# A macaron block on one core: the mix stage's weights are loaded in the first routing, its assignment and mix additions change places, expert weights are issued first

## The chip, the cores and the metric

The kernel runs on one core of a Trainium2 chip. The metric is the device time of one execution in microseconds (us). Every engine runs a stream of instructions of its own, in the written order: TensorE (PE in the profile, its weight loads PEld), VectorE (DVE), ScalarE (ACT), GpSimd (POOL) and SyncE (SP, which here only starts transfers). Semaphores tie the streams together. Transfers (DMAs) go through 16 DMA engines that all queues share.

## The reference

x holds 8 sequences of 1024 tokens of width 256, so 8192 tokens. Three sublayers follow each other, each on a layer-normalised input, and each adds to x:

```python
x = x + 0.5 * ffn(layernorm(x), router, w1, b1, w2, b2)     # 16 experts, top 2
x = x + attn(layernorm(x), maa_*, Wr, Wk, Wv, Wo, gate_*, decay_*, u, ln_g, ln_b)
x = x + 0.5 * ffn(layernorm(x), router, w1, b1, w2, b2)
```

The ffn routes each token to its two best experts of 16. Each expert has room for 1280 tokens; a token's place in its expert is the running count of the tokens that came before it, and one that finds no room is dropped. The kept ones are scaled by the softmax of the two logits, renormalised. An expert is 256 to 1024, GELU, 1024 to 256.

The attn is a linear recurrence with decay (RWKV6). For each token it mixes the normalised row with the one before, in five ways (w, k, v, r, g) whose weights depend on the data; it forms r, k, v, a gate and a decay; per head of 64 it runs S = w S + k v with y = r (S + u k v); it normalises y per head with gain ln_g and shift ln_b, multiplies by the gate, and applies Wo.

## The kernel before, in words

Six stages run one behind the other, with a barrier of all engines between two of them, so that nothing of one stage overlaps the next: `constants` (iotas, ones, the triangle of ones called `before`), `route a`, `experts a`, `mix_and_route`, which also does the second routing, and `experts b`.

*route* (L128 to L430) takes 16 groups of 512 tokens, four tiles of 128, through a software pipeline. VectorE normalises, picks the top two (`choose`), counts, and computes each token's slot, gate values and row (`assign`); POOL writes the rows to their slots with indirect DMAs of 128 rows each, eight for a group (L424, 128 in all). SP loads x, and at the end copies x into the accumulator `acc_a`, in pieces.

*experts* (L432 to L856) goes two experts at a time through 8 rounds. At the stage's start SP issues, in this order: the eight gathers of the first block of x (`load`, L553; 64 KB each), the first two weight pieces (`weights`, L542; 512 KB each), a small table of tails, the next two weight pieces. ScalarE casts each weight piece to a high part (L678), VectorE forms the low part (L777), then transposes the gathered x (L789) and splits it (L793, L795); TensorE's first product (L617) needs both. From then on two weight buffers are reloaded as they come free.

*mix_and_route* (L859 to L2022) works in groups of 512 tokens, 16 in all (NG), in steps s from -2 to 18. Each step holds pieces of up to six groups, written out by hand in one order per engine (VectorE L1384 to L1440, POOL L1538 to L1565, TensorE L1952 to L2022): X = s+2 is normalised and transposed, F = s+1 is mixed and projected, L = s goes through the recurrence, K = s-1 gets its output, R = s-2 is routed (logits, `choose`, prefix), Z = s-3 is assigned and scattered.

The recurrence of a group is a scan over 8 levels. On level n TensorE multiplies RP (the r rows) by KS (the k rows) into PP, VectorE copies the entries that the level's mask allows into A (`keep`, L1223), and multiplies half of RP (`decay_right`, L1236) and half of KS (`decay_left`, L1247) by the decay over the level's span (together `factors`, L1236 and L1247), which the next level's product needs. So TensorE and VectorE pass the levels to each other, with other work written between.

The names that matter below: `mix_in` (VectorE L1193) writes `tmp`, `mix_add` (POOL L1472) adds it to the row and gives `xf`, the operand of the products with Wr (L1890) and its kin. A group has ten of them; 8 and 9 are the last, and the product with Wr needs them. `gate` is POOL's product L1514 of Y with the gate. `choose(R)` is VectorE's top two, from the logits (L1302) over `dif` (L1313) to the counts `cnt` (L1325). Behind it come the sum over the group's four tiles, `sumc` (L1329), and the running total `seen` (L1333). TensorE's prefix (L1945 to L1949) sums counts into each token's position by five kinds of product: `before` times the counts; ones times the counts of tile 0, 1 and 2, for the later tiles; ones times `seen`. `assign(Z)` (VectorE L1347 to L1377) turns positions into slots and rows, with `den` (L1354) and the slot indices `sidx` (L1358) on the way; POOL's `scatter(Z, ...)` (L1525) writes the rows to `slots_b`, four indirect DMAs before the gate and four behind it.

At this stage's start SP issues three groups of x, then the 26 weight loads of the stage, then a fourth group and the clears of the slots. TensorE waits for all 26 before its first instruction, ScalarE and POOL before step -1. In step -2 VectorE also builds the level masks (`masks`, L1152 to L1165, 44 small operations on integers) and takes the mean out of Wv (`centre_wv`, L1170 to L1174).

## Time and profile before

| | us |
|---|---|
| median of 3 runs | 3165.88 (3165.73 to 3168.65) |
| profiled execution, its time | 3170.44 |
| profiled execution, its span | 3168.7 |
| TensorE busy | 2797.7 (88%) |
| VectorE busy | 2007.0 (63%) |
| ScalarE busy | 1567.9 (49%) |
| POOL busy | 1263.5 (40%) |

The span is what the trace covers, from the first instruction to the last; the execution's own time is a little longer. Busy shares are means over stages with different limits: the first routing ends near 261, the first expert stage runs from 268.9, the mix stage from 1208.7, the last expert stage from 2219.1. Four lines of the page's picture of the span:

```profile
PE   6353999999999994899999998975799999999997
...
POOL 2552232222322223456676767744122323223233
PEclk9999999999999996999999999965899999999998
DMA  9824454444545427201111101101554444544444
```

Each digit is the busy share in one of 40 equal slices of 79.2 us, in tenths, 9 being 90% or more; PEclk is TensorE's granted clock, in tenths of full speed. Counted from 1, slices 5 to 15 lie in the first expert stage, 17 to 28 in the mix stage, 30 to 40 in the last expert stage. In a timeline row the bracket at the end gives how long the engine had been idle before that instruction, and what ended it. Times in the trace count from the start of the span.

### The profile page before, as it was taken

The numbers are of one execution on the slowest core, as the hardware profiler recorded it, in microseconds if no ns is written. First come the engines' busy times: TensorE is split into PE (matmuls) and PEld (weight loads), VectorE is DVE, ScalarE is ACT, GpSimd is POOL, SyncE is SP. The second block draws the span as 40 slices with busy tenths as digits, with TensorE's granted clock in tenths as the row PEclk, the third lists the DMA queues.
The fourth block names the chain that finished last, engine by engine and source line by source line (L and its number), as shares of the span: only waits on it lengthen the run. The fifth ranks groups of instructions, "written<-read, shape, count | busy, mean of one in ns | idle before, by whom it ended". The sixth has DMA issues, their size and how long they took to land. (4 is left out here: it accounts for less than half of the span.)

```text
span 3168.7 us, 63544 instructions
## 1 busy us (share of the span) xinstructions
PE 2797.7 (88%) x22016; PEld 2269.5 (72%) x22016; DVE 2007.0 (63%) x4585; ACT 1567.9 (49%) x2717; POOL 1263.5 (40%) x1072
## 2 busy tenths in 40 slices
PE   6353999999999994899999998975799999999997
PEld 6343888888888882566666666664688888888886
DVE  5353666666666653678888888853566666666664
ACT  5232665666666652344444443421465656656563
POOL 2552232222322223456676767744122323223233
PEclk9999999999999996999999999965899999999998
DMA  9824454444545427201111101101554444544444
GB/s 341 283 73 106 86 94 79 88 87 85 94 78 89 87 28 251 81 15 42 35 49 35 49 32 39 39 29 45 114 96 87 84 79 87 95 86 83 80 74 146
DMA packets 540965, 281.28 MB, mean 89 GB/s; under 512 B 397591, under 2 KB 503131, under 8 KB 540480
## 3 DMA queue, kind: packets, MB, share of 16 engines
q1 hardware_dynamic: 482848, 203.20, 25.5%
q0 software_dynamic: 57888, 75.16, 13.8%
q8 instruction: 128, 2.10, 0.3%
q14 instruction: 101, 0.83, 0.1%
HBM read 150.83 MB, written 146.41 MB: 94 GB/s over the span
## 5 line engine op out<-in xcount | busy, mean ns | idle before, releaser
L719 POOL DMA_INDIRECT acc_a<-ae_ob,ae_to x160 | 259.8, 1624 | 679.8 <-ACT ae_ob L672 614.3
L719 POOL DMA_INDIRECT acc_b<-be_ob,be_to x150 | 242.9, 1619 | 643.4 <-ACT be_ob L672 592.0
L690 ACT ACTIVATE be_h<-be_pH,b 128x512 f32<-128x512 f32 (+1 forms) x384 | 236.6, 616 | 362.2 <-PE be_pH L617 335.9
L690 ACT ACTIVATE ae_h<-ae_pH,b 128x512 f32<-128x512 f32 (+1 forms) x384 | 236.6, 616 | 344.8 <-PE ae_pH L617 325.7
L1472 POOL TENSOR_TENSOR m_xf<-m_tmp,m_xT 128x512 f32<-128x512 f32 x160 | 181.2, 1159 | 120.8 <-DVE m_tmp L1193 120.7
L1525 POOL DMA_INDIRECT slots_b<-m_row,m_sidx x128 | 152.9, 1194 | 84.2 <-issue 84.2
L1767 PEld LDWEIGHTS m_PP<-m_RP,m_KS 64*64 64x64 f32 x6656 | 121.1, 139 | 88.6 <-issue 87.5
L424 POOL DMA_INDIRECT slots_a<-ar_row,ar_sidx x128 | 125.5, 981 | 133.1 <-issue 117.3
L1767 PE MATMUL m_PP<-m_RP,m_KS 64*64 64x64 f32 x6656 | 135.7, 226 | 37.8 <-DVE m_A L1223 36.7
L1236 DVE TENSOR_TENSOR m_RP<-m_RP,m_tot 128x512 f32<-128x512 f32 x96 | 95.5, 995 | 81.0 <-PE m_PP L1767 80.9
L1193 DVE SCALAR_TENSOR_TENSOR m_tmp<-m_B,m_ch,m_xx 128x512 f32<-128x512 f32 x160 | 111.9, 740 | 47.4 <-PE m_B L1857 37.5
L617 PE MATMUL ae_pH<-ae_xT0h,ae_w_0h 128*128 128x512 f32 (+1 forms) x256 | 87.9, 343 | 56.3 <-DVE ae_xT0l L795 54.1
L644 PE MATMUL be_pO<-be_w,be_hT3h 128*128 128x512 f32 x320 | 118.5, 400 | 4.7 <-DVE be_hT3l L812 4.6
L617 PE MATMUL be_pH<-be_xT0h,be_w_0h 128*128 128x512 f32 (+1 forms) x256 | 88.5, 346 | 38.2 <-DVE be_xT0l L795 33.8
L644 PE MATMUL be_pO<-be_w,be_hT0h 128*128 128x512 f32 x320 | 118.7, 401 | 1.4 <-DVE be_hT0l L812 1.2
L644 PE MATMUL ae_pO<-ae_w,ae_hT0h 128*128 128x512 f32 x320 | 118.5, 401 | 1.5 <-DVE ae_hT0l L812 1.3
L644 PE MATMUL be_pO<-be_w,be_hT1h 128*128 128x512 f32 x320 | 117.3, 397 | 1.4 <-DVE be_hT1l L812 1.3
L644 PE MATMUL ae_pO<-ae_w,ae_hT3h 128*128 128x512 f32 x320 | 117.1, 396 | 0.1
L644 PE MATMUL ae_pO<-ae_w,ae_hT1h 128*128 128x512 f32 x320 | 117.1, 396 | 0.0
L644 PE MATMUL be_pO<-be_w,be_hT2h 128*128 128x512 f32 x320 | 117.1, 396 | 0.0
L644 PE MATMUL ae_pO<-ae_w,ae_hT2h 128*128 128x512 f32 x320 | 117.0, 396 | 0.0
L812 DVE TENSOR_TENSOR ae_hT0l<-ae_h,ae_hT0h 128x512 fp32r<-128x512 f32 (+1 forms) x96 | 57.8, 603 | 90.1 <-ACT ae_hT0h L690 90.1
(340 smaller groups left out, 9054.3 us busy)
## 6 DMA issues: line engine op xcount, KB each, us to landing
ae_stage<-in_w SPq DMA_DIRECT2D x64, 512.0 KB, 3.4
be_stage<-in_w SPq DMA_DIRECT2D x64, 512.0 KB, 3.4
slots_a<-empty SPq DMA_DIRECT2D x5, 4160.0 KB, 25.3
slots_b<-empty SPq DMA_DIRECT2D x5, 4160.0 KB, 31.5
ae_xq<-slots_a SPq DMA_DIRECT2D x256, 64.0 KB
be_xq<-slots_b SPq DMA_DIRECT2D x256, 64.0 KB
ar_xin<-in_x SPq DMA_DIRECT2D x16, 512.0 KB, 10.5
m_xin<-acc_a SPq DMA_DIRECT2D x16, 512.0 KB, 5.0
```

The lines of the kernel that those rows point to most:

```text
L424: pool.indirect_dma_start(S.slots[tag][:, :], bass.IndirectOffsetOnAxis(ap=sidx[u][:, q, k:k + 1], axis=0), row[u][:, q, :], None, bounds_ ...
L617: t = pe.matmul(pH[c % 2][:, 0:SIZES[b]], w1[u][a][:, k, f * P:(f + 1) * P], xT[(u * BLOCKS + b) % 2][z][:, k, 0:SIZES[b]], start=(n == 0) ...
L644: pe.matmul(to[:, q % 2, :], hT[s][HI][:, ts], w2[u][:, f, :, :].rearrange("p s d -> p (s d)"), start=(f == 0), stop=(f == FC - 1), skip_g ...
L690: t = act.activation(dst[:, 0:SIZES[b]], pH[c % 2][:, 0:SIZES[b]], ACT.Gelu, bias=S.b1[:, bass.ds(i * (2 * FC) + (u * FC + f), 1)])
L719: pool.indirect_dma_start(S.acc[tag][:, :], bass.IndirectOffsetOnAxis(ap=to[m][:, q:q + 1], axis=0), ob[m][:, q, :], None, bounds_check=T ...
L812: dve.tensor_tensor(hT[s][LO][:, 0:SIZES[b]], h32[c % 2][:, 0:SIZES[b]], hT[s][HI][:, 0:SIZES[b]], ALU.subtract).then_inc(h_split, 1)
L1193: drains(dve.scalar_tensor_tensor(out=tmp[m % TMP][:, :], in0=bank(f"M{m}", g)[:, :], scalar=ch[:, 1 + f, k:k + 1], in1=xx[:, k, :], op0=A ...
L1236: dve.tensor_tensor(rp[:, :, 1, :], rp[:, :, 1, :], pieces(l)[:, :, 0:1].to_broadcast([P, DC * GT >> (l + 1), 1 << l]), ALU.mult).then_inc ...
L1472: pool.tensor_tensor(xf[f][:, k, :], tmp[m % TMP][:, :], xT[g % 2][:, k, 1:GT + 1], ALU.add).then_inc(mixed, 1)
L1525: pool.indirect_dma_start(S.slots["b"][:, :], bass.IndirectOffsetOnAxis(ap=sidx[w][:, q, k:k + 1], axis=0), row[w][:, q, :], None, bounds_ ...
L1767: t = pe.matmul(PP[c * N:c * N + N, h, to], ks[rows, r, ts], rp[rows, r, ss], start=True, stop=True, skip_group_check=True)
```

## The change

Four things change.

1. The 26 weight loads of the mix stage, the masks and the centring of Wv leave that stage. The tables live in a new class `MixTables`, for all of the stages up to the mix. SP issues the loads in the first routing, behind the loads of x and ahead of the copies into the accumulators; VectorE builds masks and centres Wv there behind the last `assign`; the two iotas go into `constants`. In the mix stage the waits for all of these go.
2. In both expert stages SP issues the first two weight pieces ahead of the first gathers of x, and only four of the eight gathers; the other four (the second half of the width) are issued by ScalarE, as its first instructions.
3. The mix stage's prefix becomes two kinds of product: `before` times the counts, and ones times `run`, the running count ahead of each of the four tiles. VectorE keeps `run`: three dependent additions ahead of the prefix, and one behind them for the next group, in place of the reduction to `sumc` and the addition to `seen`.
4. In each step VectorE's `assign(Z)` comes behind `factors(L, 3)` and `keep(L, 4)`, not ahead of them; POOL's mix additions 8 and 9 come ahead of its first four scatters, not behind them.

```diff
@@ route, SP @@
+                for dst, src in S.mix.loads:
+                    sp.dma_start(dst, src).then_inc(weights_loaded, 16)
                 n = T // KEEPS
...
@@ route, VectorE, behind the last step @@
+                masks()
+                centre_wv()
...
@@ experts, SP @@
-                load(0, 0, 0)
                 for k in range(2):
                     weights(0, 0, k)
+                load(0, 0, 0, (0,))
                 load_tails(0, 0)
...
@@ experts, ScalarE @@
+                for j in range(QUADS):
+                    cs = slice(P + j * BLK, P + j * BLK + BLK)
+                    act.dma_start(xq[0][j * BLK:(j + 1) * BLK, 1, :].rearrange("i (n d) -> i n d", d=BLK),
+                                  x_d[0][:, 0:FULL // BLK, cs]).then_inc(xq_loaded[0], 16)
                 for k in range(4):
                     weights_high(0, 0, k)
...
@@ mix_and_route, SP @@
-                for g in range(3):
+                for g in range(4):
                     load(g)
-                for dst, src in loads:
-                    sp.dma_start(dst, src).then_inc(weights_loaded, 16)
-                load(3)
...
@@ mix_and_route, VectorE, choose @@
+                    dve.wait_ge(counts_ready, g + 1)
+                    for j in range(GQ - 1):
+                        ins = dve.tensor_tensor(run[u][:, j + 1, :], run[u][:, j, :], cnt[u][:, j, :], ALU.add)
+                        if j < GQ - 2:
+                            c(ins)
+                            c.settle()
+                    ins.then_inc(run_ready, 1)
                     if g + 1 < NG:
-                        dve.wait_ge(counts_ready, g + 1)
-                        c(dve.tensor_reduce(sumc[:, :], cnt[u][:, :, :].rearrange("p q e -> p e q"), AX.X, ALU.add))
+                        dve.wait_ge(run_ready, g + 2)
+                        filled(dve, "C", g - 1)
+                        c(dve.tensor_tensor(run[1 - u][:, 0, :], run[u][:, GQ - 1, :], cnt[u][:, GQ - 1, :], ALU.add))
                         c.settle()
-                        filled(dve, "C", g - 1)
-                        dve.wait_ge(seen_ready, g + 1)
-                        dve.tensor_tensor(seen[1 - u][:, :], seen[u][:, :], sumc[:, :],
-                                          ALU.add).then_inc(seen_ready, 1)
...
@@ mix_and_route, VectorE, a step @@
                     if live(F):
                         clamp(F, 1)
+                    factors(L, 3)
+                    keep(L, 4)
                     if live(Z):
                         assign(Z)
-                    factors(L, 3)
-                    keep(L, 4)
                     if live(F):
                         for m in range(8, 10):
                             mix_in(F, m)
...
@@ mix_and_route, POOL, a step @@
-                    if live(Z):
-                        scatter(Z, (0, 1))
                     if live(F):
                         for m in range(8, 10):
                             mix_add(F, m)
+                    if live(Z):
+                        scatter(Z, (0, 1))
                     if live(K):
                         gate(K)
                         root_spread(K)
...
@@ mix_and_route, TensorE @@
                 def prefix(g):
                     u = g % 2
-                    pe.wait_ge(counts_ready, g + 1)
-                    pe.wait_ge(seen_ready, g + 1)
+                    pe.wait_ge(run_ready, g + 2)
                     b = fill("C", g)[:, 0:GQ * E].rearrange("p (q e) -> p q e", e=E)
                     pe.matmul(b, S.before[:, :], cnt[u][:, :, :], start=True, stop=False)
-                    for j in range(GQ - 1):
-                        pe.matmul(b[:, j + 1:, :], S.ones[:, :],
-                                  cnt[u][:, j:j + 1, :].to_broadcast([P, GQ - 1 - j, E]), start=False, stop=False)
-                    fills_up(pe.matmul(b, S.ones[:, :], seen[u][:, :].unsqueeze(1).to_broadcast([P, GQ, E]),
-                                       start=False, stop=True), "C", g)
+                    fills_up(pe.matmul(b, S.ones[:, :], run[u][:, :, :], start=False, stop=True), "C", g)
...
     for s in STEPS:
-                    if s == -2:
-                        pe.wait_ge(weights_loaded, 16 * len(loads))
```

VectorE, one step of the mix loop, before: from the last decay of the clamp (`m_wl`) through the start of the assignment (`m_pos` to `m_sidx`) and its end (`m_row`) to the level-3 factors (the two of shape 128x64x8) and the copy into `m_A`.

```order
L1201 TENSOR_SCALAR m_wl<-m_B,m_ch 128x512
L1347 TENSOR_REDUCE m_pos<-m_pex 128x8
L1349 TENSOR_SCALAR m_over<-m_pos 128x8
L1350 SCALAR_TENSOR_TENSOR m_slot<-m_ef,m_pos 128x8
L1352 TENSOR_SCALAR m_kept<-m_pos 128x8
L1354 TENSOR_SCALAR m_den<-m_ex 128x4
L1358 TENSOR_TENSOR m_sidx<-m_slot,m_over 128x8
...
L1377 TENSOR_TENSOR m_row<-m_gt 128x4
L1236 TENSOR_TENSOR m_RP<-m_RP,m_tot 128x64x8
L1247 TENSOR_TENSOR m_KS<-m_KS,m_tot 128x64x8
L1223 COPY_PREDICATED m_A<-m_lev,m_PP 128x64x8
L1193 SCALAR_TENSOR_TENSOR m_tmp<-m_B,m_ch,m_xx 128x512 x2
```

The same stretch now:

```order
L1183 TENSOR_SCALAR m_wl<-m_B,m_ch 128x512
L1217 TENSOR_TENSOR m_RP<-m_RP,m_tot 128x64x8
L1228 TENSOR_TENSOR m_KS<-m_KS,m_tot 128x64x8
L1204 COPY_PREDICATED m_A<-m_lev,m_PP 128x64x8
L1332 TENSOR_REDUCE m_pos<-m_pex 128x8
L1334 TENSOR_SCALAR m_over<-m_pos 128x8
L1335 SCALAR_TENSOR_TENSOR m_slot<-m_ef,m_pos 128x8
L1337 TENSOR_SCALAR m_kept<-m_pos 128x8
L1339 TENSOR_SCALAR m_den<-m_ex 128x4
L1343 TENSOR_TENSOR m_sidx<-m_slot,m_over 128x8
...
L1362 TENSOR_TENSOR m_row<-m_gt 128x4
L1175 SCALAR_TENSOR_TENSOR m_tmp<-m_B,m_ch,m_xx 128x512 x2
```

The 16 instructions of the assignment moved behind the three of level 3; both stay ahead of the two `tmp` that POOL's mix additions 8 and 9 wait for.

POOL, the same step, before: the shift and scale by ln_b and ln_g (`m_KR`, `m_G`), the four scatters, the mix additions (`m_xf`), the gate (`m_Y`) and a small spread.

```order
L1503 TENSOR_TENSOR m_KR<-m_G,m_ln_b 128x1024
L1507 TENSOR_TENSOR m_G<-m_G,m_ln_g 128x1024
L1525 DMA slots_b<-m_row,m_sidx 20480x260 x4
L1472 TENSOR_TENSOR m_xf<-m_tmp,m_xT 128x512 x2
L1514 TENSOR_TENSOR m_Y<-m_Y,m_G 128x1024
L1495 TENSOR_TENSOR m_rvar<-m_mvar,m_minus_half 128x16
```

The same stretch now:

```order
L1486 TENSOR_TENSOR m_KR<-m_G,m_ln_b 128x1024
L1490 TENSOR_TENSOR m_G<-m_G,m_ln_g 128x1024
L1455 TENSOR_TENSOR m_xf<-m_tmp,m_xT 128x512 x2
L1508 DMA slots_b<-m_row,m_sidx 20480x260 x4
L1497 TENSOR_TENSOR m_Y<-m_Y,m_G 128x1024
L1478 TENSOR_TENSOR m_rvar<-m_mvar,m_minus_half 128x16
```

The two additions and the four scatters changed places; the gate stands behind both in either order.

SP at the start of the first expert stage, before: the gathers of x (`ae_xq`), weight pieces (`ae_stage`), the table of tails.

```order
L553 DMA ae_xq<-slots_a 32x16x32 x8
L542 DMA ae_stage<-in_w 128x1024 x2
L559 DMA ae_tails<-slots_a 128x10x4
L542 DMA ae_stage<-in_w 128x4x256 x2
L553 DMA ae_xq<-slots_a 32x16x32 x8
```

The same place now:

```order
L582 DMA ae_stage<-in_w 128x1024 x2
L593 DMA ae_xq<-slots_a 32x16x32 x4
L599 DMA ae_tails<-slots_a 128x10x4
L582 DMA ae_stage<-in_w 128x4x256 x2
L593 DMA ae_xq<-slots_a 32x16x32 x8
```

The first two weight pieces stand ahead of the gathers, of which SP keeps four; the other four are ScalarE's first transfers.

## Rows read from the trace of the kernel before

**Rows 1.** Timeline, mix stage's start (start, us, engine, line, operation, [idle before]).
```profile
1217.09 2.08 ACT L1590 ACTIVATE m_KR<-m_xin,m_shift,m_rstd 128x256 f32<-128x256 f32 x4 [20.60 <-POOL m_shift L1482]
...
1222.02 0.22 DVE L1165 TENSOR_TENSOR m_diag<-m_tmp 128x64 int32<-128x64 int32 x1
...
1228.78 1.97 PE L1775 MATMUL m_PT<-ident,m_KR 128*128 128x128 f32 x8 [34.77 <-DMA m_ln_b<-in_ln_b]
```

**Rows 2.** Timeline, start of the first expert stage, all engines.
```profile
268.93 4.06 SPq L553 DMA_DIRECT2D ae_xq<-slots_a  x8
...
277.20 1.04 ACT L678 CAST ae_w_0h<-ae_stage 128x1024 fp32r<-128x1024 f32 x1 [51.20 <-DMA ae_stage<-in_w]
...
281.05 0.70 DVE L789 STREAM_TRANSPOSE ae_x<-ae_xq 128x512 f32<-128x512 f32 x1
...
285.13 0.79 PE L617 MATMUL ae_pH<-ae_xT0h,ae_w_0h 128*128 128x512 f32 x1 [54.05 <-DVE ae_xT0l L795]
...
297.39 0.50 PE L617 MATMUL ae_pH<-ae_xT0h,ae_w_0h 128*128 128x512 f32 x1 [0.76 <-ACT ae_hT2h L690]
```

**Rows 3.** Windows, 1 us there (engines' busy shares, clock, DMA share, GB/s).
```profile
278.00:279.00 1.00, 0.00 (x0) 0.00 (x0) 0.72 (x1) 0.42 (x2) 0.00 (x0) 1.00 0.21 6
```

**Rows 4.** Timeline, start of the last expert stage, all engines.
```profile
2219.14 4.08 SPq L553 DMA_DIRECT2D be_xq<-slots_b  x8
...
2230.66 0.70 DVE L789 STREAM_TRANSPOSE be_x<-be_xq 128x512 f32<-128x512 f32 x1
...
2248.84 0.80 PE L617 MATMUL be_pH<-be_xT0h,be_w_0h 128*128 128x512 f32 x1 [2.59 <-ACT be_hT2h L690]
```

**Rows 5.** Timeline of TensorE, two successive steps of the mix loop.
```profile
1576.62 3.70 PE L1890 MATMUL m_B<-m_xf,m_Wr 128*128 128x512 f32 x8 [1.03 <-POOL m_xf L1472]
...
1584.58 0.79 PE L1947 MATMUL m_B<-m_cnt,ones 128*128 128x48 f32 x6
...
1586.77 1.15 PE L1767 MATMUL m_PP<-m_RP,m_KS 64*64 64x64 f32 x32 [1.12 <-DVE m_A L1223]
...
1631.24 3.70 PE L1890 MATMUL m_B<-m_xf,m_Wr 128*128 128x512 f32 x8 [1.05 <-POOL m_xf L1472]
```

**Rows 6.** Timeline of VectorE, one of these steps.
```profile
1561.43 2.34 DVE L1354 TENSOR_SCALAR m_den<-m_ex 128x4 f32<-128x4 f32 x1
1563.81 2.28 DVE L1358 TENSOR_TENSOR m_sidx<-m_slot,m_over 128x8 uint32<-128x8 f32 x1
...
1575.65 3.77 DVE L1236 TENSOR_TENSOR m_RP<-m_RP,m_tot 128x512 f32<-128x512 f32 x1 [2.10 <-PE m_PP L1767]
...
1583.38 0.14 DVE L1313 TENSOR_TENSOR m_dif<-m_top 128x4 f32<-128x4 f32 x1
...
1584.29 0.26 DVE L1329 TENSOR_REDUCE m_sumc<-m_cnt 128x16 f32<-128x64 f32 x1
...
1584.69 0.69 DVE L1236 TENSOR_TENSOR m_RP<-m_RP,m_tot 128x512 f32<-128x512 f32 x1
```

**Rows 7.** Timeline of POOL, the same step.
```profile
1568.50 1.32 POOL L1525 DMA_INDIRECT slots_b<-m_row,m_sidx  x1 [2.44 <-issue]
...
1574.40 2.16 POOL L1472 TENSOR_TENSOR m_xf<-m_tmp,m_xT 128x512 f32<-128x512 f32 x2
1576.50 2.37 POOL L1514 TENSOR_TENSOR m_Y<-m_Y,m_G 128x1024 f32<-128x1024 f32 x1
```

**Rows 8.** Windows of 18.2 us, same part of two successive steps.
```profile
1503.00:1521.20 18.20, 17.50 (x196) 15.26 (x189) 14.72 (x28) 7.79 (x12) 11.56 (x8) 0.81 0.09 31
1557.60:1575.80 18.20, 17.44 (x298) 15.14 (x290) 15.52 (x30) 9.22 (x15) 11.10 (x8) 1.00 0.09 31
```

**Rows 9.** Timeline of VectorE and POOL, end of the first routing.
```profile
242.82 0.17 DVE L303 TENSOR_TENSOR ar_sidx<-ar_slot,ar_over 128x8 uint32<-128x8 f32 x1 [1.06 <-DVE ar_den L298]
...
246.20 0.15 DVE L322 TENSOR_TENSOR ar_row<-ar_gt 128x4 f32<-128x4 f32 x1
...
260.21 0.98 POOL L424 DMA_INDIRECT slots_a<-ar_row,ar_sidx  x1 [0.30 <-issue]
```

More of the change, by code:

```diff
@@ L945, in mix_and_route @@
         cnt = [sb(f"cnt{u}", [P, GQ, E]) for u in range(2)]
-        sumc = sb("sumc", [P, E])
-        seen = [sb(f"seen{u}", [P, E]) for u in range(2)]
+        run = [sb(f"run{u}", [P, GQ, E]) for u in range(2)]
         pex = sb("pex", [P, GQ * TOPK, E])
```

175 lines of the change are left out of this document (89 added, 86 removed).

## The prediction

> **What bounds the kernel now.** I read four views, in this order. The timeline of all engines at the two kinds of stage starts first: there nothing overlaps, so a wait is span. In the mix stage the first TensorE instruction starts at 1228.78 and had been idle 34.77 us; what ended that is the load of ln_b, the last of the 26 weight loads which SP issues behind three x loads [rows 1]. Its operand, the normalised group, was there at 1217.09 + 2.08 = 1219.17, so 9.6 us of the wait belong to the weights alone. In the first expert stage SP issues eight x gathers for 4.06 us before the first weight; ScalarE starts on the weight at 277.20, the first transpose comes at 281.05, 12.1 us after the stage began, TensorE at 285.13, after 16.2 [rows 2]. By then the DMA engines had long been done: their share is 0.21 in the slice after 278, so they fell idle near 278.2, and I put the last gather at 278.4 [rows 3]. The last expert stage has the same start: its first transpose comes 11.5 us after its first issue [rows 4].
>
> Third, one step of the mix loop, VectorE beside POOL. Steps from 5 on take 1631.24 - 1576.62 = 54.62 us from one Wr product to the next, and TensorE waits there 1.03 us for POOL's last mix additions and 1.12 us ahead of level 7 for VectorE [rows 5]. VectorE is not short of work but held: the decay multiplication of level 4 takes 3.77 us in place of some 0.6, and it ends 0.55 us after POOL's gate product ends (1576.50 + 2.37 = 1578.87), which followed the mix additions without a gap [rows 6, 7]. The tiny den of the assignment, four elements a partition, takes 2.34 us, as long as one of POOL's 1024-element products [rows 6]. Fourth, the granted clock: in the stretch 1503.0 to 1521.2 it is 0.81 on average, that is (1 - 0.81) x 18.2 / 0.5 = 6.9 us at 1.2 GHz, though TensorE had been busy; the same part of the next step is at 1.00, 2.4 GHz [rows 8].
>
> **Part 1, mix weights and masks leave the mix stage.** The first product then waits for its operand: 1219.2 in place of 1228.8, -9.6 us [rows 1]. Behind it everything follows on that product, so it shifts whole. SP's five clears of the slots now start earlier by the issue of the 26 loads, behind x loads that are issued ahead of them; I see nothing late next. The clock at the start can shift by a few us either way; I take -9.5, bounds -6 and -11.
>
> What it costs in the first routing: 26 loads join SP's queue behind the x loads, ahead of the copies into the accumulators, and nobody in that stage but the last VectorE work waits for them. The masks and the centring stand behind the last assignment, which ends at 246.4, while POOL scatters until 260.21 + 0.98 = 261.2 [rows 9]. Run free, that is 44 operations of some 0.2 us [rows 1], two of the 0.69 us that 512 elements take [rows 6] and a small one: 10 us at most, and it hides. But beside the scatter VectorE's dependent steps wait: 1.06 us ahead of one of them [rows 9]. The moved code has 23 such waits; at 1.06 each it would need 10 + 24 = 34 us. In the 15 us to 261.2 that does 44% of it, 5 to 6 us remain, and 266.8 is still ahead of the 268.93 at which SP starts the next stage [rows 2], by 2.1 us. I take +0.5, bounds 0 and +5 (the barrier may need more than those 2.1, and the loads' own traffic may push the scatters).
>
> **Part 2, expert weights first, half of the first gathers issued by ScalarE.** The weights' issue comes 273.03 - 268.93 = 4.1 us earlier, so the weight work of ScalarE and VectorE ends near 277. The transposes then wait for the gathers: the same bytes, landed by 278.4 if the DMA engines take as long as now [rows 3]. First transpose 278.4 in place of 281.05: -2.65, which I take since the bytes are the same; -4.1 if the two queues overlap better. Next is the second expert's weights, whose first load ScalarE awaits; TensorE stood 0.76 us behind that in the first stage [rows 2] and 2.59 in the last [rows 4]. Their issue moves up with the end of the first weight splits, some 4 us, TensorE's need by 2.7: 1.3 of the wait goes. So -2.7 - 0.7 = -3.4 for the first stage, -2.5 - 1.3 = -3.8 for the last. Bounds for both together: 0 (the gathers, now shared by two queues, hold the weights back until 278) and -12.
>
> In a sentence apart: the Trainium skill, page DMA: Bandwidth & Descriptors, section Issuing engines are not separate DMA queues, says that transfers from ScalarE and SP share the same 16 engines, so the second issuer saves issue time alone; by that rule it would be the small end, -2.65, and not -4.1. No row here has gathers issued by ScalarE to try it on.
>
> **Part 3, prefix in two products.** Each step loses three of five product groups, 0.79 us for six instructions [rows 5], on an engine that then waits for VectorE anyway. VectorE has four dependent adds of about 0.2 us where a reduction and an add took 0.40 (1584.29 to the multiplication behind them at 1584.69; the first starts in [rows 6]): +0.4 us. The first product now needs the third add, 0.6 later than the counts. In a full-clock step this costs 0.4; where TensorE is late it gives up to 0.6 back. At the end of the stage, two steps with nothing else, -0.5 in all.
>
> **Part 4, assignment and mix additions reordered.** 13 steps (3 to 15) have it. Followed in the step of rows 6 and 7: the decay and mask of level 3 need not wait behind the assignment; den and its neighbour sidx run when POOL has finished its two products, so den's hold of 2.3 us and a like one of sidx (2.28) go and the assignment takes about 2.4. The tmp of mix 8 is then ready near 1571, and POOL adds at 1571.1 to 1573.3 in place of 1574.40 to 1576.56 [rows 7]. The Wr wait of 1.03 goes [rows 5]. Then come the four scatters, 5.9 us (1568.50 to 1574.40 now, rows 7), until about 1579.4, and only then the gate, 1579.4 to 1581.8 in place of 1576.50 to 1578.87. Level 4's multiplication now finds POOL in the scatters and is not held: everything behind it comes 3.0 us earlier, so dif is reached at 1583.38 - 3.0 = 1580.4 [rows 6]. That is inside the moved gate, and dif reads two operands in SBUF as the held multiplication did. It waits until 1581.8: 1.5 us gained of 3.0, 1.1 after part 3. If the gate starts 0.3 earlier it catches the operation ahead of choose and 0.2 is left; 1.4 if later. I take 0.8.
>
> In a step with the 6.9 us at 1.2 GHz TensorE brings level 5 some 3.4 us later. Before, the gate was over by then. Now level 4's multiplication starts near 1579.1 and the gate begins in the middle of it or of its partner: between 0.7 and 2.4 us lost on the way to level 7. I take 1.5.
>
> The rule behind this is in the Trainium skill, page SBUF — State Buffer, section Who interferes with whom: a VectorE instruction with two SBUF inputs and a GpSimd instruction that reads SBUF exclude each other for the whole instruction, and the one that issues second waits. The 3.77 us of rows 6 agree. By it the hold is not removed by the reordering but given to whichever two-input operation meets the gate next, and all of part 3's adds are of that kind; that is the last rival below.
>
> How many of the 13 steps will have a slow stretch is not to be read off: before, the step of the first window had one and the next had none [rows 8], and from there on I found the steps alike; a new step length may put them elsewhere against the clock's changes. With 8 full and 5 slow: -6.4 + 7.5 = +1.1. Bounds: 13 x -1.4 = -18, 13 x 2.4 = +31.
>
> **Sum.** -9.5 + 0.5 - 3.4 - 3.8 - 0.5 + 1.1 = -15.6. The profiled execution took 3170.44 (span 3168.7 and 1.7 around it), so 3154.8 for it; it stands 4.6 above the median 3165.88 of three runs, from which the forecast is 3150.3 us.
>
> **Rivals.** (a) The mix loop gains as the stage starts do: the gate falls behind dif, or slow stretches stay with two steps. Full-clock steps at -1.4: 11 x -1.4 + 2 x 0.7 = -14; total -16.7 - 14 = -31, 3135. For it: the equal steps at full clock before. Against it: dif and gate meet by my count. Chance 0.15.
> (b) The work moved into the first routing comes out there: 34 us of VectorE beside the scatter and the loads' traffic, at +5 or more, and gathers on two queues give nothing at the expert starts. -9.5 + 5 - 0.5 + 1.1 = -3.9, 3162, which is no change. For it: the 1.06 us waits [rows 9]. Against it: 7.7 us between the last scatter and the next stage [rows 2, 9]. Chance 0.15.
> (c) Slower: the gate, which now stands behind four scatters, holds the way to level 7 in nearly each step, 2.4 us in each of 13, +31 against -16.7: 3180. It decides from 16.7 / 13 = 1.3 us a step on. For it: the held operations of rows 6 and the slow-clock reckoning; against it: in a full-clock step the old order had a hold of 3.2 at the same place. Chance 0.08.
> The change as written does what it says: no product is left waiting on the weights in the mix stage, so that rival gets nothing.
>
> **How the numbers follow.** Forecast 0.62 with its own range 3142 to 3159; (a) 0.15, (b) 0.15, (c) 0.08. The range to hold eight in ten takes most of (a) and (b): 3133 to 3163. What a measurement of this kernel tells from no change is 0.2%, 6.3 us. Faster: 0.62 + 0.15 and a little of (b), 0.79; same 0.13; slower 0.08.
>
> **What would show it.** The first transpose of the mix stage 2.1 us after ScalarE begins its four normalising operations, idle before it ended by them, not by a DMA: part 1. First expert transposes at their stage's start plus 9.5 and 9.0 us, where 12.1 and 11.5 stand now: part 2. No Wr wait on POOL, den at 0.2 us, the hold of over 2 us moved to dif or to level 4 in slow-clock steps, level 7's wait still there, step length between 53.2 and 56.5: parts 3 and 4. SP's first expert issue later than 270 would show (b); a step length of 56 in most steps would show (c) and make the forecast wrong.

## The result, and the profile after

The changed kernel takes 3213.9 us (median of 7 runs, 3208.7 to 3220.5), the kernel before 3168.1 (8 runs, 3165.7 to 3170.3): a ratio of 1.0146, interval 1.0135 to 1.0158. It is 46 us slower, where 15.6 us faster were forecast, and outside the stated range. The profiled execution took 3214.2 us, its span is 3212.5.

The stages' times, read from SP's first transfers of each stage and from the first and last Wr product of the mix loop, in the two profiled executions:

| us | before | after | difference |
|---|---|---|---|
| first routing | 268.9 | 269.8 | +0.9 |
| first expert stage | 939.7 | 934.8 | -4.9 |
| mix stage to its first Wr product | 60.8 | 50.8 | -10.1 |
| first to last Wr product (15 steps) | 797.7 | 852.1 | +54.3 |
| from there to the last expert stage | 151.9 | 157.7 | +5.8 |
| last expert stage | 949.6 | 947.3 | -2.2 |

So parts 1 and 2 gained 16.3 us, and the mix loop lost 60. The stage starts first. Timeline of after, all engines, start of the mix stage and of both expert stages:

```profile
1204.62 2.04 SPq L1124 DMA_DIRECT2D m_xin<-acc_a  x4
...
1213.16 2.07 ACT L1569 ACTIVATE m_KR<-m_xin,m_shift,m_rstd 128x256 f32<-128x256 f32 x4 [20.74 <-POOL m_shift L1465]
...
1215.29 1.11 PE L1752 MATMUL m_PT<-ident,m_KR 128*128 128x128 f32 x4 [25.34 <-ACT m_KR L1569]
...
269.78 0.82 SPq L582 DMA_DIRECT2D ae_stage<-in_w  x2
269.79 2.16 ACTq L747 DMA_DIRECT2D ae_xq<-slots_a  x4
...
277.24 0.71 DVE L833 STREAM_TRANSPOSE ae_x<-ae_xq 128x512 f32<-128x512 f32 x1 [0.18 <-DMA ae_xq<-slots_a]
...
2265.15 0.82 SPq L582 DMA_DIRECT2D be_stage<-in_w  x2
...
2274.39 0.71 DVE L833 STREAM_TRANSPOSE be_x<-be_xq 128x512 f32<-128x512 f32 x1 [0.97 <-DMA be_xq<-slots_b]
```

TensorE's first instruction now follows ScalarE's normalised rows (2.13 us after 1213.16) and no DMA; it stands 10.7 us behind the stage's first transfer, where it stood 20.1 behind it (1228.78 [rows 1], the stage from 1208.7). The first transposes come 7.5 and 9.2 us after their stage's start, where 12.1 and 11.5 stood [rows 2, 4].

Then the loop. Windows over the eleven steps from the fourth to the fifteenth Wr product, before and after (busy us of PE, PEld, DVE, ACT, POOL, then the granted clock):

```profile
1414.03:2013.52 599.49, 555.18 (x8084) 386.09 (x8079) 512.68 (x1113) 256.10 (x402) 415.16 (x403) 0.99 0.12 40
```

```profile
1396.83:2050.74 653.91, 589.26 (x8018) 406.48 (x8012) 472.76 (x1134) 254.09 (x402) 413.20 (x403) 0.93 0.11 37
```

VectorE is busy 40 us less: most of the held time is gone. And TensorE has lost (1 - 0.93) x 653.9 = 46 us to the low clock where it lost 6; half the length of the low stretches themselves, added up, gives 44 and 7. One step of after; first the timeline of TensorE:

```profile
1554.88 1.16 PE L1744 MATMUL m_PP<-m_RP,m_KS 64*64 64x64 f32 x64
...
1561.31 5.38 PE L1884 MATMUL m_B<-m_Wv,m_xf 128*128 128x256 f32 x16
1566.62 1.15 PE L1744 MATMUL m_PP<-m_RP,m_KS 64*64 64x64 f32 x49
1568.17 0.35 PE L1744 MATMUL m_PP<-m_RP,m_KS 64*64 64x64 f32 x6 [0.40 <-issue]
1568.94 0.35 PE L1744 MATMUL m_PP<-m_RP,m_KS 64*64 64x64 f32 x5 [0.42 <-issue]
1569.68 0.34 PE L1744 MATMUL m_PP<-m_RP,m_KS 64*64 64x64 f32 x4 [0.40 <-issue]
1569.95 3.70 PE L1867 MATMUL m_B<-m_xf,m_Wr 128*128 128x512 f32 x8
...
1578.17 0.43 PE L1919 MATMUL m_B<-m_cnt,before 128*128 128x64 f32 x2 [1.08 <-DVE m_run L1310]
...
1580.50 1.15 PE L1744 MATMUL m_PP<-m_RP,m_KS 64*64 64x64 f32 x32 [1.67 <-DVE m_A L1204]
```

The same step, POOL's timeline:

```profile
1561.25 3.12 POOL L1455 TENSOR_TENSOR m_xf<-m_tmp,m_xT 128x512 f32<-128x512 f32 x2 [4.88 <-DVE m_tmp L1175]
1564.54 1.34 POOL L1508 DMA_INDIRECT slots_b<-m_row,m_sidx  x1 [0.17 <-issue]
...
1569.73 2.36 POOL L1497 TENSOR_TENSOR m_Y<-m_Y,m_G 128x1024 f32<-128x1024 f32 x1
```

And VectorE's:

```profile
1556.12 0.80 DVE L1217 TENSOR_TENSOR m_RP<-m_RP,m_tot 128x512 f32<-128x512 f32 x1 [4.80 <-PE m_PP L1744]
...
1558.58 0.16 DVE L1339 TENSOR_SCALAR m_den<-m_ex 128x4 f32<-128x4 f32 x1
...
1570.69 1.97 DVE L1217 TENSOR_TENSOR m_RP<-m_RP,m_tot 128x512 f32<-128x512 f32 x1 [5.11 <-PE m_PP L1744]
...
1577.52 0.59 DVE L1310 TENSOR_TENSOR m_run<-m_run,m_cnt 128x16 f32<-128x16 f32 x3
```

A window inside the V product (the last three figures are the granted clock, the DMA share and GB/s):

```profile
1562.00:1565.60 3.60, 3.60 (x10) 2.86 (x10) 3.54 (x3) 0.59 (x1) 3.43 (x3) 0.53 0.01 2
```

Four things are to be seen. The V product (L1884) takes 5.38 us, where it takes 3.7 at full clock: the granted clock was 0.53 in its middle, so nearly all of that window ran at 1.2 GHz. Level 5's product, 1.16 us when it runs through, comes in four pieces with gaps of 0.4 us that the trace puts down to no engine, while POOL's scatters run (1564.54 to 1569.7): 3.33 us from its start to Wr. den takes 0.16 us where it took 2.34 [rows 6], but VectorE idled 4.80 us ahead of the level-3 factors. And TensorE waits 1.08 us for the third addition of `run` and 1.67 ahead of level 7, where it waited 1.12 for level 7 [rows 5].

Level 5 comes in pieces in eight of the eleven steps. In the other three it begins 0.4 us behind the first scatter and is recorded as running through. One of these, all engines:

```profile
1683.62 1.47 PE L1744 MATMUL m_PP<-m_RP,m_KS 64*64 64x64 f32 x64
...
1687.43 0.98 POOL L1508 DMA_INDIRECT slots_b<-m_row,m_sidx  x1 [0.30 <-issue]
...
1688.46 2.88 DVE L1217 TENSOR_TENSOR m_RP<-m_RP,m_tot 128x512 f32<-128x512 f32 x1 [4.20 <-issue]
1689.30 0.59 ACT L1626 COPY m_RP<-m_B 128x512 f32<-128x512 f32 x1 [4.98 <-remote]
```

Here VectorE's level-4 factors begin 3.4 us after level 5's product (1685.1), as the last scatter ends; in before they begin within 0.1 us of it. ScalarE's copy of the product with Wr begins 4.3 us behind Wr's start (1685.03), where it begins 2.1 behind it in before. Whether these engines or TensorE's signals to them are late, the trace does not tell. Level 6 starts 7.7 us behind Wr's start in these three steps, 4.2 in the full-clock steps of before.

### The profile page after: what moved, and what is told of

Its sections match the earlier page's. It is cut to its first block and busy times, and to the rows that moved or that the text cites. A ratio compares the mean times of both kernels' runs of the same rounds, so it can differ in the third digit from the quotient of the medians.

```text
span 3212.5 us, 63383 instructions
## 1 busy us (share of the span) xinstructions
PE 2829.8 (88%) x21920; PEld 2286.5 (71%) x21920; DVE 1970.9 (61%) x4618; ACT 1567.1 (49%) x2717; POOL 1261.3 (39%) x1072
## 5 line engine op out<-in xcount | busy, mean ns | idle before, releaser
L1455 POOL TENSOR_TENSOR m_xf<-m_tmp,m_xT 128x512 f32<-128x512 f32 x160 | 191.9, 1224 | 201.5 <-DVE m_tmp L1175 201.5
L1744 PEld LDWEIGHTS m_PP<-m_RP,m_KS 64*64 64x64 f32 x6656 | 131.0, 143 | 115.6 <-issue 114.0
L1744 PE MATMUL m_PP<-m_RP,m_KS 64*64 64x64 f32 x6656 | 149.0, 230 | 62.5 <-DVE m_A L1204 53.4
L1217 DVE TENSOR_TENSOR m_RP<-m_RP,m_tot 128x512 f32<-128x512 f32 x96 | 88.9, 926 | 175.2 <-PE m_PP L1744 148.6
L1508 POOL DMA_INDIRECT slots_b<-m_row,m_sidx x128 | 137.3, 1073 | 64.5 <-issue 64.5
## 6 DMA issues: line engine op xcount, KB each, us to landing
ar_xin<-in_x SPq DMA_DIRECT2D x16, 512.0 KB, 10.1
```

Of the source, the lines that this page charges most:

```text
L1217: dve.tensor_tensor(rp[:, :, 1, :], rp[:, :, 1, :], pieces(l)[:, :, 0:1].to_broadcast([P, DC * GT >> (l + 1), 1 << l]), ALU.mult).then_inc ...
L1455: pool.tensor_tensor(xf[f][:, k, :], tmp[m % TMP][:, :], xT[g % 2][:, k, 1:GT + 1], ALU.add).then_inc(mixed, 1)
L1508: pool.indirect_dma_start(S.slots["b"][:, :], bass.IndirectOffsetOnAxis(ap=sidx[w][:, q, k:k + 1], axis=0), row[w][:, q, :], None, bounds_ ...
L1744: t = pe.matmul(PP[c * N:c * N + N, h, to], ks[rows, r, ts], rp[rows, r, ss], start=True, stop=True, skip_group_check=True)
```

## Experiments

All kernels of the experiments carry parts 1 and 2; what else each has stands with it. Each ratio is to the runs of before on the same chip; differences between kernels of different sessions are those of their medians, with 4 to 10 us of play. "Falls" are the times at which the granted clock goes to 1.2 GHz between the third and the last Wr product, counted in windows of 0.4 us; "ahead" are those up to 12 us ahead of a Wr product's start, "behind" those up to 21 us behind one. The step is the mean from the fourth to the fifteenth Wr product. Steps and falls are those of the one profiled execution.

| kernel | us | ratio to before, interval | step | falls ahead + behind |
|---|---|---|---|---|
| before | 3168.1 | 1 | 54.5 | 4 + 0 |
| starts_only (parts 1, 2) | 3151.8 | 0.9946, 0.9930 to 0.9963 | 54.7 | 6 + 1 |
| no_reorder (1, 2, 3) | 3179.0 | 1.0035, 1.0020 to 1.0051 | 55.9 | 9 + 5 |
| no_prefix (1, 2, 4) | 3193.8 | 1.0069, 1.0052 to 1.0086 | 58.0 | 9 + 5 |
| after (1 to 4) | 3213.9 | 1.0146, 1.0135 to 1.0158 | 59.4 | 10 + 11 |
| assign_only (1, 2, half of 4) | 3186.6 | 1.0050, 1.0033 to 1.0067 | 57.2 | 12 + 8 |
| pool_only (1, 2, other half of 4) | 3184.1 | 1.0055, 1.0035 to 1.0075 | 57.6 | 12 + 10 |

### Undoing the parts

no_reorder undoes part 4, no_prefix part 3 (the prefix's lines in the diff of the change, reversed), starts_only both. assign_only has the old prefix and undoes POOL's half of part 4. no_reorder against after, VectorE and POOL; assign_only has the second hunk only:

```diff
+                    if live(Z):
+                        assign(Z)
                     factors(L, 3)
                     keep(L, 4)
-                    if live(Z):
-                        assign(Z)
...
+                    if live(Z):
+                        scatter(Z, (0, 1))
                     if live(F):
                         for m in range(8, 10):
                             mix_add(F, m)
-                    if live(Z):
-                        scatter(Z, (0, 1))
```

> Parts 1 and 2 alone: the mix weights and masks in the first routing, the expert weights first; prefix and order of the mix loop as before. The trace after shows -16.3 us in the stage starts and routing (first routing +0.85, first expert stage -4.9, mix start to its first Wr product -10.1, last expert stage -2.2) and +60 in the rest of the mix stage. Theory A (the new order of the mix loop is the loss) and theory B (the prefix is the loss) both expect 3152 +- 3 and mix steps of 54.6 us. Theory C (the shifted start puts the steps otherwise against the clock's changes) expects slow-clock stretches in most steps here too, and over 3180.

> Parts 1, 2 and 4: after with the old five-product prefix. Theory A (the order: scatters fall beside TensorE's level 5, whose products then come in pieces with gaps of 0.4 us, the gate falls on level 4's multiplication, TensorE idles and its clock falls) expects 3195 to 3215. Theory B (the prefix: three products fewer and a wait for the third addition leave TensorE idle ahead of level 7, and its clock falls) expects about 3145 to 3155.

> Parts 1, 2 and 3: after with the order of the mix loop as before. Theory A expects 3150 +- 6 and steps of some 55 us at full clock, no 0.4 us gaps in level 5. Theory B expects 3190 to 3215 with slow-clock stretches in most steps.

> Parts 1 and 2, and of part 4 the assignment's move alone: POOL still scatters ahead of mix additions 8 and 9. The rows are then ready near the end of POOL's two products, so the scatters should start some 4 us earlier than before, beside TensorE's longer products and not beside level 5, and the gate should be over before level 4's multiplication. If the loss is the scatters' place (theory A), this has none: 3135 to 3152, steps of 53.5 to 54.6. If the loss is the assignment's move itself (two factors ahead of it, rows later), 3170 or more.

starts_only takes 3151.8 us, as theories A and B had it and as the prediction's own sum for parts 1 and 2 (-16.2): theory C falls. It is the fastest kernel of this study, 0.54% ahead of before. But neither A nor B holds alone: the prefix adds 27.2 us by itself (no_reorder), the reordering 42.1 (no_prefix), both 62.2. And the assignment's move, which should have been the harmless half, adds 34.8. POOL's half alone adds 32.4 (pool_only, below), so the two halves of part 4 do not add up to its 42.1.

What the slower ones share is the clock. Two windows of no_reorder, ahead of a fall and in it:

```profile
1612.50:1617.60 5.10, 5.01 (x112) 4.08 (x110) 4.89 (x15) 1.85 (x4) 2.69 (x2) 1.00 0.00 0
1617.60:1624.40 6.80, 6.80 (x24) 5.90 (x24) 3.82 (x5) 0.81 (x2) 5.88 (x6) 0.50 0.23 81
```

What TensorE did there, by its timeline:

```profile
1612.55 1.16 PE L1744 MATMUL m_PP<-m_RP,m_KS 64*64 64x64 f32 x64
1613.65 2.00 PE L1806 MATMUL m_B<-m_St,m_RP 64*128 64x64 f32 x32
1615.58 1.50 PE L1844 MATMUL m_B<-m_lorag,m_maa_w2r 32*128 32x256 f32 x8
1617.00 3.08 PE L1911 MATMUL m_B<-rwT,m_ygT 128*128 128x16 f32 x16
1619.92 5.92 PE L1884 MATMUL m_B<-m_Wv,m_xf 128*128 128x256 f32 x16
```

TensorE was busy 5.01 of the 5.10 us before the clock fell, but with products on a part of the array or of 16 and 64 columns. The Trainium skill (TensorE: Matmul & The Clock Gate, What's actually happening) has the clock gated by how busy the engine has lately been; here it fell behind a stretch that is 98% busy in the profile, so the profile's busy share alone does not foretell a fall. The other place is behind Wr, where TensorE waits for VectorE ahead of level 7: in after, PE was busy 0.23 of the 1.90 us from 1578.6.

### The step's length, the narrow products, and POOL's half

starts_extra2 lengthens the step of starts_only by 0.44 us of wide products; order_old_extra7 lengthens no_reorder's by 1.55; order_old_logits_late moves the narrow logits behind V; pool_only is the other half of part 4.

```diff
 def project(g, name, w, f):            # starts_extra2: 1 + 1; order_old_extra7: 4 + 3
+    for j in range(EXTRA[a] if name == "K" else 0):
+        pe.matmul(b[:, 0:D], w[:, 0, 0:P], xf[f][:, 0, 0:D], start=True, stop=True)
...
-if live(R): logits(R)                  # order_old_logits_late
 if live(F): values(F)
+if live(R): logits(R)
```

> Parts 1 and 2 alone, with two extra 128x256 products (0.44 us) a step ahead of the K projection, whose result is overwritten. So far: the step that no slow-clock stretch disturbs is 54.61 us before and 53.04 with the new prefix, so parts 3 and 4 do shorten it, but with them most steps contain slow stretches (1.7 to 8.5 us lost a step), with the old step next to none. Theory D: the clock falls at a beat of its own, and only where TensorE has just waited or done narrow products; a step of 54.6 meets the same harmless places each time, any other length drifts over the two places that are sensitive (ahead of Wr; levels 6 and 7). It expects slow stretches in many steps here and 3165 or more. Theory E: what a step contains decides, not its length. It expects steps of 55.0 at full clock and 3152 + 13 x 0.44 = 3158 +- 3.

> Parts 1, 2 and 3 (no_reorder, 3179) with seven extra 128x256 products (1.55 us) a step ahead of the K projection, overwritten: an undisturbed step becomes 53.04 + 1.55 = 54.6. Theory D expects fewer slow stretches than in no_reorder and a faster kernel though it does more work: 3150 to 3168. Theory E expects the same stretches and 3179 + 13 x 1.55 = 3199.

> Parts 1, 2 and 3, and TensorE does the router's logits (16 narrow products of 16 columns) behind the V projection, not ahead of it, so that the run of narrow products ahead of V is 2 us shorter and broken by the wide ones. If the slow stretches ahead of Wr are owed to that run of narrow products (part of D), they become fewer: 3140 to 3165. If they are owed to the beat alone, 3179 as in no_reorder.

> Parts 1 and 2 and of part 4 POOL's order alone: mix additions 8 and 9 ahead of the first four scatters, the assignment where it was. The additions wait for their tmp, 1571, so the scatters start some 5 us later than before and the gate with them: it should hold level 4's or 5's factors. If POOL's order is the larger half of part 4's loss, 3175 to 3195, with 0.4 us gaps in level 5; if the assignment's move is, 3150 to 3165.

starts_extra2: 3172.3 us (ratio to before 1.0015, 1.0005 to 1.0026). 5.7 us of work cost 20.5, with 13 falls in place of 7. Theory E falls: in before and in starts_only eight and six steps in a row stand at 54.6 us without a fall, and 0.8% more work breaks that. But theory D fails its own test: order_old_extra7 takes 3237.6 us (1.0223, 1.0206 to 1.0240), slower than E's 3199 too; most of its steps are 61.3 us, each with 5.1 lost to the clock. A length of 54.6 was never reached, since the extra products also brought new waits (1.1 us a step ahead of the Wo product, for ScalarE). order_old_logits_late: 3182.2 (1.0052, 1.0036 to 1.0069), no better than no_reorder: 17 falls, and V now waits 1.2 us a step for the tmp that has to leave its bank. pool_only: 3184.1, in the range expected if POOL's order were the larger half, with the pieces in level 5 as in after and the gaps as often (24 in eleven steps; 19 in after, 20 in no_prefix, none in before, starts_only and no_reorder, 2 in assign_only).

### Wide products at the two places

warm1, warm2 and warm12 are no_reorder, after_warm12 is after, with products of constants whose result is overwritten:

```diff
+def warm(b, n):
+    for j in range(n):
+        pe.matmul(b[:, :], S.ones[:, :], Wo[:, :, :].rearrange("p c d -> p (c d)"), start=True, stop=True)
 def logits(g):
     b = fill("L", g)
+    warm(b, 2)                     # warm1, warm12
...
 def prefix(g):
+    warm(fill("C", g), 2)          # warm2, warm12
...
+    warm(fill("LG", X), 3)         # warm2, warm12
     level(L, 7)
```

> Parts 1, 2 and 3 (no_reorder, 3179), and two 128x512 products of constants (0.9 us a step) ahead of the router's logits, in the middle of the narrow products that come before V; their result is overwritten. In the runs so far the clock fell at two places of the step only: from 12 us to 5 us ahead of the Wr product, during or behind the narrow products (9 of 14 falls in no_reorder), and 6 to 15 us behind its start, where TensorE waits ahead of level 7 (5 of 14). If what TensorE does there decides whether the clock falls, the first kind becomes rare (under 4) and the kernel takes 3179 - 9 x 2.5 + 12 = 3165 +- 6. If the falls are owed to something else, they stay at 8 to 10 and it takes 3191.

> Parts 1, 2 and 3, and five wide products of constants at the second place, two ahead of the prefix and three ahead of level 7 (2.2 us a step, of which about 2 lies in TensorE's waits for VectorE). If the waits there let the clock fall, the second kind of fall becomes rare (5 to at most 1) and the kernel takes 3165 to 3175. If not, 3179 to 3190.

> Both fillings together on parts 1, 2 and 3. If the clock falls because of what TensorE does at the two places, next to no fall is left, steps are 54 to 55 us and the time is 3150 to 3162, with 3 us more work for TensorE a step than in no_reorder. If the falls are owed to something else, 3190 or more.

> After with both fillings. If the clock is the larger part of the loss of after (46 us of slow clock between the 4th and the 15th Wr product, against 6 before), 3165 to 3190; what stays above warm12 is owed to level 5 in pieces and the gate on VectorE's factors. If the clock is a by-product, 3214 or more.

| kernel | us | ratio to before, interval | step | falls ahead + behind |
|---|---|---|---|---|
| warm1 | 3176.2 | 1.0029, 1.0019 to 1.0039 | 56.2 | 0 + 7 |
| warm2 | 3186.4 | 1.0058, 1.0040 to 1.0075 | 57.8 | 13 + 0 |
| warm12 | 3186.7 | 1.0053, 1.0037 to 1.0070 | 56.5 | 0 + 0 |
| after_warm12 | 3228.2 | 1.0181, 1.0164 to 1.0198 | 59.6 | 1 + 3, all at Wr's start |

The same windows of warm12, eleven steps:

```profile
1408.48:2030.25 621.77, 603.69 (x8172) 401.54 (x8166) 506.28 (x1134) 253.79 (x402) 409.09 (x403) 1.00 0.12 39
```

This shows that what TensorE does at the two places brings the falls about: each filling takes away the falls at its own place, all of them, and leaves those at the other (7 behind Wr in warm1, 13 ahead of it in warm2). The longer step is not the reason: kernels without fillings whose steps are 55.9 to 58.0 us long fall at both places. But the times expected with fewer falls were missed, in all four, and after_warm12 came out where the clock was called a by-product. The wide products cost about what the falls had cost, so that nothing came back: warm12 runs at full clock and its step is 56.5 us. And after_warm12, with four falls at Wr's start, is still 41.5 us slower than warm12. The clock was not the whole of the loss; the reordering has a price of its own.

### The same fillings on the parts

starts_warm12, reorder_warm12 and assign_warm12 put both fillings of warm12, two products ahead of V and five behind Wr, into starts_only, no_prefix and assign_only. gate_first is no_prefix with POOL's gate ahead of the scatters.

```diff
 # gate_first
 mix_add(F, 8..9)
+if live(K): gate(K)
 if live(Z): scatter(Z, (0, 1))
 if live(K):
-    gate(K)
     root_spread(K)
```

> Control: parts 1 and 2 (3151.8) with the five wide products of warm12 a step (two in the narrow stretch ahead of V, two ahead of the prefix, three ahead of level 7 is what warm12 has; the same here), prefix and order as before. Without falls of the clock here and in warm12, the difference of the two is the prefix's own cost. Theory F (the prefix costs 0.4 to 0.6 us a step by VectorE's longer chain, the rest of its +27 us came from falls of the clock): 3178 to 3182, steps of 55.9 to 56.1 against warm12's 56.5. Theory G (the prefix has no cost of its own, or a gain): 3186 or more.

> Parts 1, 2 and 4 with the same fillings, old prefix. Against starts_warm12 it gives the reordering's own cost without falls ahead of V and at level 7: after_warm12 stands 41.5 us above warm12. If level 5 in pieces is its core (level 5's start to Wr's start 3.3 us in place of 2.2 or less), steps of 58.5 to 59 and 35 to 45 us above starts_warm12, and in assign_warm12 no pieces. If the clock was its core, within 10 us of starts_warm12.

> Parts 1 and 2, the assignment's move alone, and the fillings. If POOL's order (scatters just ahead of level 5) carries the reordering's own cost, this is within 8 us of starts_warm12, and assign_only's 35 us over starts_only were falls of the clock. If the move itself costs, 15 to 40 us above starts_warm12.

> Parts 1, 2 and 4 with POOL's gate ahead of the four scatters (mix additions 8 and 9, gate, scatters), old prefix, no fillings. The scatters then start some 2.4 us later, with level 5 or behind it, and the gate is over before VectorE's level-4 factors come. If level 5 comes in pieces because scatters stand just ahead of it, the pieces go and the step is the shortest so far without falls: 53 to 54, and 3140 to 3175, depending on falls of the clock. If pieces stay, 3185 to 3200 as in no_prefix.

starts_warm12: 3195.2 us (1.0089, 1.0066 to 1.0112), no fall, step 57.2. So with TensorE at full clock the new prefix has no cost of its own: the steps of warm12, 56.5, are 0.7 shorter, close to what the three products took (0.79 [rows 5]). Its median stands 8.5 us below, but these are two sessions, and in the profiled executions it is 3.5 above, so the saving in the whole time is not resolved. Theory F falls, G holds. reorder_warm12: 3239.9 (1.0227, 1.0210 to 1.0245), 44.7 above starts_warm12, as expected; its step, 60.6, is longer than the 58.5 to 59 expected. From level 5's start to Wr's start it takes 3.4 to 3.5 us in every one of the eleven steps, where starts_warm12 takes 1.1: that is 2.4 of the 3.3 us by which the step is longer. It is not free of falls: seven lie within 1 us of Wr's start and cost 10 us in the eleven steps. assign_warm12: 3219.5 (1.0148, 1.0119 to 1.0176), 24.3 above it with no fall and at clock 1.00: the move itself costs, and the expectation that POOL's order carries the whole falls. Its step beside that of starts_warm12 shows why. Timeline of starts_warm12, all engines, from level 4's product to Wr:

```profile
1670.54 2.34 DVE L1336 TENSOR_SCALAR m_den<-m_ex 128x4 f32<-128x4 f32 x1
...
1673.65 1.16 PE L1740 MATMUL m_PP<-m_RP,m_KS 64*64 64x64 f32 x64
...
1676.67 0.69 DVE L1218 TENSOR_TENSOR m_RP<-m_RP,m_tot 128x512 f32<-128x512 f32 x1
...
1677.60 1.34 POOL L1504 DMA_INDIRECT slots_b<-m_row,m_sidx  x1 [2.43 <-issue]
...
1686.35 3.70 PE L1863 MATMUL m_B<-m_xf,m_Wr 128*128 128x512 f32 x8
```

And the same stretch of assign_warm12:

```profile
1692.19 1.16 PE L1740 MATMUL m_PP<-m_RP,m_KS 64*64 64x64 f32 x64
...
1693.42 0.80 DVE L1218 TENSOR_TENSOR m_RP<-m_RP,m_tot 128x512 f32<-128x512 f32 x1 [4.61 <-PE m_PP L1740]
...
1695.34 0.27 DVE L1329 TENSOR_REDUCE m_pos<-m_pex 128x8 f32<-128x128 f32 x1
...
1698.64 1.09 POOL L1504 DMA_INDIRECT slots_b<-m_row,m_sidx  x1 [4.97 <-issue]
...
1706.23 3.70 PE L1863 MATMUL m_B<-m_xf,m_Wr 128*128 128x512 f32 x8 [1.19 <-POOL m_xf L1451]
```

In the old order the assignment, its held den with it, ran while VectorE had to wait for level 4's product anyway: the product ended at 1674.8, the factors began at 1676.7, only 1.9 us late. In the new order VectorE idles 4.61 us there, and the assignment starts behind it. The scatters begin 6.4 us after level 4's start, not 4.0, the mix additions behind them are late, and TensorE waits 1.19 us for them ahead of Wr. The gate is late with them and holds level 4's factors for longer, 3.95 us in place of 2.05.

gate_first: 3188.7 us (1.0065, 1.0045 to 1.0085), as no_prefix. Its pieces did not go, they moved. TensorE's timeline of gate_first:

```profile
1786.79 1.16 PE L1741 MATMUL m_PP<-m_RP,m_KS 64*64 64x64 f32 x64
1787.88 3.70 PE L1864 MATMUL m_B<-m_xf,m_Wr 128*128 128x512 f32 x8
1791.52 0.92 PE L1741 MATMUL m_PP<-m_RP,m_KS 64*64 64x64 f32 x46
1792.80 0.36 PE L1741 MATMUL m_PP<-m_RP,m_KS 64*64 64x64 f32 x4 [0.36 <-issue]
...
1795.10 0.56 PE L1741 MATMUL m_PP<-m_RP,m_KS 64*64 64x64 f32 x9 [0.47 <-issue]
```

POOL's timeline there:

```profile
1789.16 1.35 POOL L1504 DMA_INDIRECT slots_b<-m_row,m_sidx  x1 [0.17 <-issue]
...
1793.37 0.97 POOL L1504 DMA_INDIRECT slots_b<-m_row,m_sidx  x1 [0.30 <-issue]
```

In this step level 5, now ahead of the scatters, runs through in 1.16 us; level 6, now beside them, takes 4.1, as in four others of the eleven. So a level's 64 short products meeting the four scatters cost 2 to 3 us there, whichever level it is; no run took the scatters away. In before the scatters lay beside the logits and V, 16 products each.

## Why the prediction was wrong

**Part 1** was right in mechanism and size: -9.45 us to the first TensorE instruction, -9.5 forecast. In the first routing the moved VectorE work ran from 244.5 to 254.6 beside POOL's scatters without the dependent waits that rival (b) priced at 1.06 each: it needed 10 us, not 34, and that rival falls. The next stage's start moved by 0.9; over the kernels of this study it lies anywhere between 264.9 and 273.1, so the profile of one execution does not resolve this term.

**Part 2** had the sign: -3.4 and -3.8 forecast, -4.9 and -2.2 in after, -3.5 and -7.2 in starts_only. The two queues brought the first gathers of the first stage in 7.5 us, not the 9.5 for which the bytes stood; there the first transpose moved by 4.7 and the large end, -4.1, was nearer. By the rule of the Trainium skill quoted in the prediction (DMA: Bandwidth & Descriptors, Issuing engines are not separate DMA queues) it would have been the small end, -2.65: that missed in the first stage and fits the last, where the first transpose moved by 2.3. The last stage's whole time lies between 941.8 and 948.9 over the kernels with part 2, so its term is not resolved.

**Part 3** failed in the clause that TensorE "then waits for VectorE anyway" and that what is lost or gained there is a fraction of a microsecond, -0.5 us in all. At full clock the two products do save some 0.7 us a step (warm12 against starts_warm12). But in the kernel as it stands part 3 costs 27.2 us. In the profiled executions of no_reorder and starts_only the loop is 13.8 us longer, and the eleven steps lose 15 us more to the clock; the falls double, 7 to 14. So the term that part 3 lacked is the clock. The wait for the third addition and the longer wait ahead of level 7 stand where it falls; that these waits, or the step's new length, bring the additional falls is argued, not shown.

**Part 4** failed in its gain and in its slow steps. The additions, the scatters and the gate came where they were put, counted from level 4's start, and the holds of den and sidx went. But the gain was to come from two sentences: "The Wr wait of 1.03 goes" and "Level 4's multiplication now finds POOL in the scatters and is not held: everything behind it comes 3.0 us earlier", of which the sum kept 0.8 a step. These came true in none of the eleven steps: the wait did go, but something longer took its place. In eight, level 5 comes in pieces beside the scatters: from its start to Wr's start 2.6 to 3.3 us, where the full-clock steps of before took 2.2 with their wait. The multiplication then still meets the gate, and takes 1.8 to 2.0 us in place of 0.69. In the other three it begins 2.7 to 3.4 us late, as the scatters end, and takes 2.9 to 3.6. The scatters' new place was reckoned only for the gate and what VectorE meets there; level 5 in pieces and the late start were in no row and no rival. Last, the slow stretches: 5 of 13 steps were put at +1.5 us each. Every one of the eleven steps has at least one fall, and they lose 38 us more to the clock than those of before.

The prediction also did not see that the holds of den and sidx, 2.3 us each, lay mostly inside VectorE's wait for level 4's product. In starts_warm12 against assign_warm12, removing them gave 1.9 us on VectorE and brought the rows 2.5 us later, which costs 24.3 us as long as POOL scatters ahead of the additions. In after the additions come first and do not wait for the rows, so this chain is not in its loss. Both halves with the fillings cost 44.7 (reorder_warm12), most of it level 5 in pieces; POOL's half with the fillings was not run, so the price of each half in after stays open.

The hold itself went as the Trainium skill has it (SBUF — State Buffer, Who interferes with whom): with POOL idle den takes 0.16 us, and level 4's factors, meeting the gate later in its course, take 1.97 in place of 3.77 [rows 6]. Rival (c), the slower side, had 0.08; its sign was right, its mechanism, 2.4 us of hold by the gate in nearly each step, was not: in eight steps the gate's hold is 1.1 to 1.3 us, less than the 3.1 of before. At the same fillings after stands 33.0 us above the kernel without parts 3 and 4 (after_warm12 less starts_warm12), without them 62.2. By that difference about half of the loss is the edits' own and half the clock's; the fillings make TensorE the limit, and the kernels compared are of different sessions, so the division is an estimate.

Two things stay open. What holds TensorE's short products, and in three steps the engines that wait for them, back beside the scatters is not settled: the gaps have no releaser in the trace, and no run took the scatters away alone. The Trainium skill (Runtime: NRT & Kernel Launch, Instruction fetch mechanics) has each engine's instructions fetched by transfers of its own, mostly hidden; whether these are delayed here, no run shows. And why a fall-free step of 54.6 us repeats in before and starts_only, and one of 55 does not, is shown but not explained.

## What to carry to other kernels

An operation that the profile shows stretched costs only what it delays: before taking a hold away, look whether the engine would otherwise have idled for the next thing it needs. When work moves, check against every engine what runs beside its new place, TensorE's short products beside indirect DMAs among them. In a loop in which TensorE's clock stays up, a change of half a microsecond a step can cost three times that, so time each part of a change by itself: here parts 1 and 2 alone beat both kernels.

## What the runs showed of the hardware

- TensorE's clock fell to 1.2 GHz behind 5.1 us in which the profile has it busy for 5.01, with narrow products; two 128x512 products of constants in that stretch took these falls from 9 to 0, five at the waits behind Wr those from 5 to 0; each left the falls at the other place.
- 64 products of 64x64 that take 1.16 us alone take 2.7 to 3.4 in eight steps of after, while POOL issues four indirect DMAs, and 4.1 in the step shown of gate_first: after 46 to 49 at speed the rest comes in small groups with gaps of some 0.4 us. In three steps of after they take 1.4 to 1.5, and VectorE and ScalarE, which wait for TensorE there, start 2.7 to 3.4 and 2.2 us late.
- 0.44 us of TensorE work a step, 5.7 us in all, cost 20.5.
